# Local attention scores: plain float32 on 32x32 pieces of the array in place of stacked float32r parts

### What does this kernel compute?

```python
Qb = Q.reshape(Bx, H, nb, W, D)                              # W = 32, nb = 16, D = 8
Kw = jnp.concatenate([Kp[:, :, :-1], Kp[:, :, 1:]], axis=3)  # the block before and the own one
sc = jnp.einsum('bhnid,bhnjd->bhnij', Qb, Kw) / np.sqrt(D).astype(np.float32)
sc = jnp.where(mask[None, None], sc, -jnp.inf)
p = jax.nn.softmax(sc, axis=-1)
out = jnp.einsum('bhnij,bhnjd->bhnid', p, Vw)
```

### What does the change do?

The high and low parts, their stacks and the transfers for them are gone. Queries stay float32 and are spread over four heads by 4 multiplications per batch. A block of scores of one head is a float32 product with a contraction of 32 (the partitions of its head group) and 32 columns of weights, on one 32x32 piece of the array; a tile has 32 such products where it had 8. Two tiles of different head groups are issued in turn, product by product, into two banks. The order of tiles follows from that, and the pair waits for the bank of its second tile before its first product. The diff, cut to its core:

```diff
@@ names @@
-PARTS = ((0, 0), (0, 1), (1, 0), (1, 1))
-STACK = 16 * len(PARTS)
+TILES = tuple((g + i, half) for g in range(0, NG, 2) for half in range(2) for i in range(2))
@@ buffers @@
-        qpart, kpart = [sb(f"qpart{i}", [P, S], F32R) for i in range(2)], [sb(f"kpart{i}", [P, S], F32R) for i in range(2)]
-        kst = sb("kst", [P, NG, W + S], F32R)
-        qx = [sb(f"qx{g}", [P, NB, HG, W], F32R) for g in range(NG)]
+        k32 = sb("k32", [P, W + S])
+        qx = sb("qx", [P, HG, S])
@@ SyncE @@
-            def stack(dst, col, g, parts, order, done):
-                for i, part in enumerate(order):
-                    sp.dma_start(dst[W * i:W * i + W, g, col:col + S].bitcast(F32),
-                                 parts[part][W * g:W * g + W, :].bitcast(F32)).then_inc(done[g], 16)
-            stack_parts(0)
...
-                stack_parts(b + 1)
@@ GpSimd @@
-            nc.gpsimd.memset(kst[:, :, 0:W].bitcast(F32), 0.0).then_inc(kst_zero, 1)
-            pool.wait_ge(kst_zero, 1)
-            nc.gpsimd.tensor_copy(kst[:, :, 0:W], kst[:, :, 0:W].bitcast(F32)).then_inc(prep_pool, 1)
+            nc.gpsimd.memset(k32[:, 0:W], 0.0).then_inc(prep_pool, 1)
-            def split_queries(b):
...
-                nc.gpsimd.tensor_tensor(qpart[1][:, :], q32[:, :], qpart[0][:, :].bitcast(F32), ALU.subtract).then_inc(q_split, 1)
@@ ScalarE @@
                     evacuate(b + 1, "q", q32[:, :], bank[0][:, :], q_ready)
-                    evacuate(b + 1, "q", qpart[0][:, :], bank[0][:, :], q_ready)
-                    evacuate(b + 1, "k", kpart[0][:, :], bank[1][:, :], k_ready)
+                    evacuate(b + 1, "k", k32[:, W:W + S], bank[1][:, :], k_ready)
@@ VectorE @@
-            def split_keys(b):
-                dve.wait_ge(k_ready, b + 1)
-                nc.vector.tensor_tensor(kpart[1][:, :], bank[1][:, :], kpart[0][:, :].bitcast(F32), ALU.subtract).then_inc(k_split, 1)
-            def spread_queries(b, g):
-                dve.wait_ge(qst_in[g], STACK * (b + 1))
+            def spread_queries(b):
+                dve.wait_ge(q_ready, b + 1)
                 for h in range(HG):
-                    nc.vector.tensor_scalar(qx[g][:, :, h, :], qst[:, g, :].bitcast(F32).rearrange("p (n w) -> p n w", w=W),
-                                            c("hmask")[:, h:h + 1], None, ALU.mult).then_inc(q_spread, 1)
+                    nc.vector.tensor_scalar(qx[:, h, :], q32[:, :], c("hmask")[:, h:h + 1], None, ALU.mult).then_inc(q_spread, 1)
@@ VectorE transpose @@
-                j = k - NT
-                nc.vector.transpose(pT[:, j // 2, S * (j % 2):S * (j % 2) + S], ploc[:, k % 2, :]).then_inc(pT_ready, 1)
+                g, half = TILES[k - NT]
+                nc.vector.transpose(pT[:, g, S * half:S * half + S], ploc[:, k % 2, :]).then_inc(pT_ready, 1)
@@ VectorE scores_phase, mix_phase @@
-                if first(b):
-                    spread_queries(b, 0)
-                    if first(b) and k in range(NT, NSC - 2, 2):
-                        spread_queries(b, (k - NT) // 2 + 1)
...
-                    split_keys(b + 1)
                     spread_latents(b + 1)
+                if first(b + 1):
+                    spread_queries(0)
...
                     residual(b)
                     if nxt:
-                        spread_queries(b + 1, 0)
-                        spread_queries(b + 1, 1)
+                        spread_queries(b + 1)
                     normalise(b, 0, x1, x1, x1_ready)
-                if not first(b + 1):
-                    if nxt:
-                        spread_queries(b + 1, 2)
-                        spread_queries(b + 1, 3)
                     split_x1(b)
@@ TensorE @@
-                j = k - NT
-                g, half = j // 2, j % 2
-                if half == 0:
-                    pe.wait_ge(q_spread, D // HD * b + HG * (g + 1))
-                    pe.wait_ge(kst_in[g], STACK * (b + 1))
-                nc.tensor.matmul(ps[:, :], onehotb[:, :], wmaskb[:, S * half:S * half + S], start=True, stop=True)
+            def scores_of_two(b, k):
+                pe.wait_ge(p_ready, NSC * b + k - 2)
+                if k == NT:
+                    pe.wait_ge(q_spread, HG * b + HG)
+                    pe.wait_ge(k_ready, b + 1)
+                two = [(sbank[(k + i) % 4], *TILES[k - NT + i]) for i in range(2)]
+                for ps, g, half in two:
+                    nc.tensor.matmul(ps[:, :], onehotb[:, :], wmaskb[:, S * half:S * half + S], start=True, stop=True)
+                last = [None, None]
                 for u in range(UB):
-                    n = UB * half + u
-                    last = nc.tensor.matmul(ps[:, 2 * W * u:2 * W * u + 2 * W], qx[g][:, n, :, :].rearrange("p h w -> p (h w)"),
-                                            kst[:, g, W * n:W * n + 2 * W], start=False, stop=True, skip_group_check=True)
-                last.then_inc(s_full[k % 4], 1)
+                    for h in range(HG):
+                        for i, (ps, g, half) in enumerate(two):
+                            rows, n = slice(W * g, W * g + W), UB * half + u
+                            last[i] = nc.tensor.matmul(ps[W * h:W * h + W, 2 * W * u:2 * W * u + 2 * W], qx[rows, h, W * n:W * n + W],
+                                                       k32[rows, W * n:W * n + 2 * W], start=False, stop=True, skip_group_check=True)
+                for i in range(2):
+                    last[i].then_inc(s_full[(k + i) % 4], 1)
@@ TensorE scores_phase, latents @@
-                    scores(b, k)
+                    if k % 2 == 0:
+                        scores_of_two(b, k)
-                pe.wait_ge(k_split, b + 1)
+                pe.wait_ge(k_ready, b + 1)
```

More of the change, by code:

```diff
@@ L112, in layer @@
         plat = sb("plat", [P, NT, LH, NL])
-        with nc.sbuf_tensor("qst", [P, NG, S], F32R) as qst:
-            pass
         ploc, th, uu = sb("ploc", [P, 2, S]), sb("th", [P, S]), sb("uu", [P, S])
@@ L151, in layer @@
             "pooled", "q_ready", "k_ready", "gq_ready", "vs_ready", "v_ready"))
[L152 to L155, removed]
+        q_spread, gk_ready, gv_ready, t_ready = (sem(n) for n in (
+            "q_spread", "gk_ready", "gv_ready", "t_ready"))
         max_ready, p_ready, pT_ready, plT_ready = (sem(n) for n in ("max_ready", "p_ready", "pT_ready", "plT_ready"))
@@ L181, in _ @@
         def _(sp):
-            def stack(dst, col, g, parts, order, done):
-                for i, part in enumerate(order):
-                    sp.dma_start(dst[W * i:W * i + W, g, col:col + S].bitcast(F32),
-                                 parts[part][W * g:W * g + W, :].bitcast(F32)).then_inc(done[g], 16)
[L188 to L200, removed]
-                    if first(b):
-                        stack_queries(g)
-                    stack_keys(g)
             sp.dma_start(xTs[:, :], xT[0:P, :]).then_inc(xT_in, 16)
@@ L303, in mix_phase @@
             def mix_phase(b, nxt, ff):
-                if nxt:
-                    split_queries(b + 1)
                 if ff:
@@ L314, in mix_phase @@
                     normalise(b - 1)
-            split_queries(0)
             load_feed_forward()
@@ L718, in scores @@
                     pe.wait_ge(p_ready, NSC * b + k - 3)
[L719 to L723, removed]
-                j = k - NT
-                g, half = j // 2, j % 2
-                if half == 0:
-                    pe.wait_ge(q_spread, D // HD * b + HG * (g + 1))
-                    pe.wait_ge(kst_in[g], STACK * (b + 1))
-                nc.tensor.matmul(ps[:, :], onehotb[:, :], wmaskb[:, S * half:S * half + S], start=True, stop=True)
-                for u in range(UB):
-                    n = UB * half + u
-                    last = nc.tensor.matmul(ps[:, 2 * W * u:2 * W * u + 2 * W], qx[g][:, n, :, :].rearrange("p h w -> p (h w)"),
-                                            kst[:, g, W * n:W * n + 2 * W], start=False, stop=True, skip_group_check=True)
-                last.then_inc(s_full[k % 4], 1)
+                n = lats(k)
+                nc.tensor.matmul(ps[:, 0:LH * n], gqa[:, P * k:P * k + P], gka[:, :, 0:n], start=True, stop=True).then_inc(s_full[k % 4], 1)
+            def scores_of_two(b, k):
[7 more added lines that the diff above has]
+                last = [None, None]
+                for u in range(UB):
+                    for h in range(HG):
[5 more added lines that the diff above has]
+                    last[i].then_inc(s_full[(k + i) % 4], 1)
             def shift(b, k):
@@ L872, in latent_queries @@
             def latent_queries(b):
-                pe.wait_ge(q_ready, 2 * b + 2)
+                pe.wait_ge(q_ready, b + 1)
                 nc.tensor.matmul(bank[0][0:LD, :], wgqs[:, :], xTs[:, :], start=True, stop=True).then_inc(full["gq"], 1)
```

### What did one profiled run look like?

How to read it: one execution, slowest core, us unless ns; L and a number is a source line. 1 busy time by engine, 2 the same in 40 slices (tenths; PEclk the granted TensorE clock), 3 DMA queues, 4 the chain that set the end, 5 groups by cost and what they waited for, 6 DMA issues and landing times.

```text
span 292.0 us, 4617 instructions
## 1 busy us (share of the span) xinstructions
PE 241.5 (83%) x1673; PEld 173.5 (59%) x1673; DVE 193.5 (66%) x359; ACT 134.2 (46%) x256; POOL 77.4 (27%) x82
## 2 busy tenths in 40 slices
PE   2975889576364999999999999999999879869870
PEld 0535777133133886557788854677895457757660
DVE  1333786899980369886948897595799684275404
ACT  3130667501720367546936771685477151162530
POOL 6630871100200113127006330720523071003101
PEclk9995555879977589999999999999999997998997
DMA  5399320032430000033402003441010000000101
GB/s 153 91 316 269 96 83 0 1 97 66 100 100 4 0 0 2 18 92 90 105 24 60 13 0 84 105 101 34 2 37 0 2 2 0 0 3 0 36 0 36
DMA packets 13538, 16.23 MB, mean 56 GB/s; under 512 B 3120, under 2 KB 7808, under 8 KB 13520
## 3 DMA queue, kind: packets, MB, share of 16 engines
q1 hardware_dynamic: 12672, 13.03, 17.3%
q0 software_dynamic: 848, 2.96, 3.3%
HBM read 6.54 MB, written 1.05 MB: 26 GB/s over the span
## 4 chain that ended last, share of the span: by engine, by line
PE 58%; DVE 22%; issue 5%; SPq 5%; ACT 4%; DMA 4%; POOL 1%; POOLq 0%; ACTq 0%; DVEq 0%
PE bank L750 14%; PE bank L732 10%; PE bank L792 5%; PE bank L782 5%; DVE rrec L597 5%; DVE rrec L583 5%; PE bank L740 5%; SPq L185 3%; PE bank L729 3%; PE bank L808 3%; DMA kst<-kpart 3%; DVE qx L503 2%; PE bank L859 2%; PE bank L815 2%; PE bank L840 2%
## 5 line engine op out<-in xcount | busy, mean ns | idle before, releaser
L297 POOL TENSOR_TENSOR hl<-wraw,hh 128x512 fp32r<-128x512 f32 x24 | 31.7, 1328 | 78.3 <-ACT hh L383 78.3
L732 PE MATMUL bank<-kst,qx 128*128 128x64 f32 x256 | 47.8, 340 | 0.0
L541 DVE TENSOR_REDUCE nmax<-bank 128x8 fp32r<-128x512 f32 (+3 forms) x48 | 29.0, 615 | 27.8 <-PE bank L732 19.0
L732 PEld LDWEIGHTS bank<-kst,qx 128*128 128x128 f32 x256 | 44.1, 244 | 1.8
L750 PE MATMUL bank<-hh,whi 128*128 128x512 f32 x96 | 41.7, 435 | 0.4 <-POOL hl L297 0.3
L750 PE MATMUL bank<-hl,whi 128*128 128x512 f32 x96 | 38.8, 405 | 0.0
L417 ACT ACTIVATE wraw<-bank,scol 128x512 f32<-128x512 f32 x32 | 21.2, 685 | 26.7 <-PE bank L750 18.9
L503 DVE TENSOR_SCALAR qx<-qst,cst 128x512 fp32r<-128x512 f32 x64 | 31.0, 552 | 1.5 <-DMA qst<-qpart 1.5
L345 ACT ACTIVATE ploc<-bank 128x512 f32<-128x512 f32 x32 | 19.1, 596 | 20.4 <-PE bank L740 18.4
L281 POOL TENSOR_TENSOR veps<-var,eps 128x4 f32<-128x4 f32 x8 | 2.2, 274 | 91.2 <-DVE var L529 91.2
L740 PE MATMUL bank<-nmax,identr 128*128 128x512 f32 (+3 forms) x48 | 23.3, 511 | 2.5 <-DVE nmax L541 2.5
(11 more groups left out here) (125 smaller groups left out, 429.7 us busy)
## 6 DMA issues: line engine op xcount, KB each, us to landing
qst<-qpart SPq DMA_DIRECT2D x64, 64.0 KB, 2.0
kst<-kpart SPq DMA_DIRECT2D x64, 64.0 KB, 2.0
xTs<-xT SPq DMA_DIRECT2D x4, 256.0 KB, 2.8
wraw<-h1T POOLq DMA_DIRECT2D x1, 1024.0 KB, 7.3
wraw<-h2T POOLq DMA_DIRECT2D x1, 1024.0 KB, 10.1
xs<-x SPq DMA_DIRECT2D x4, 256.0 KB, 2.8
out<-yo SPq DMA_DIRECT2D x4, 256.0 KB, 2.3
pT<-const SPq DMA_DIRECT2D x1, 512.0 KB, 3.9
```

Source lines behind the costliest of these rows:

```text
L297: nc.gpsimd.tensor_tensor(hl[n][:, j, :], h32[n][:, j, :], hh[n][:, j, :].bitcast(F32), ALU.subtract).then_inc(hl_ready[n], 1)
L541: nc.vector.tensor_reduce(nmax[:, k, :], ps[:, 0:UB * n].rearrange("p (u n) -> p u n", n=n), AX.X, ALU.max, negate=True).then_inc(max_read ...
L732: last = nc.tensor.matmul(ps[:, 2 * W * u:2 * W * u + 2 * W], qx[g][:, n, :, :].rearrange("p h w -> p (h w)"), kst[:, g, W * n:W * n + 2 * ...
```

### How long did it take before?

| what | before |
|---|---|
| time, median of 3 (lowest to highest) | 296.3 us (294.58 to 297.18) |
| the profiled execution's own time | 293.8 us |
| its span | 292.0 us |
| mean granted clock of TensorE | 0.895 |
| TensorE busy | 241.5 us (83%) |
| VectorE busy | 193.5 us (66%) |
| ScalarE busy | 134.2 us (46%) |
| GpSimd busy | 77.4 us (27%) |
| packets of the DMA queue for the hardware's transfers | 12672, 13.03 MB |
| scores products (x256) | 47.8 us busy |
| spreading of queries on VectorE (x64) | 31.0 us busy |

### What was predicted before the run?

TensorE was taken to bound the kernel from the second batch on. First batch -8, between batches -4, mixes -1, scores phases +1.5, instructions +1 summed to -10.5 us: 286 us, range 277 to 299.

### Did it help?

The kernel now needs 0.81% more time.

The kernel after takes 297.7 us (median of 42 executions, 294.24 to 303.03), the kernel before 295.33 us (42, 291.99 to 299.72). The ratio is 1.0081, 95% interval 1.0059 to 1.0104: 0.8% slower. Ratios leave out executions more than 1.5% above the fastest of their kernel, and the profiled one of the kernel after is such an execution: it took 300.08 us, 2.4 us over the median, at a mean granted clock of 0.886, where those kept had 0.89 to 0.919. The profile of before comes from an execution of 293.8 us, 1.5 us under its median.

What follows compares the result with a forecast made beforehand.

Steps and rivals of the forecast that it cites:

- I add 1 us for the longer instruction stream: Whole kernel: the larger number of instructions was put at +1 us in the sum.
- two waits of about 0.5 us per scores phase: Repeated scores phases: a pair's second tile takes its bank one step earlier; net +1.5 us for three phases.
- The price of the products: Scores phases: 64 small products at 1.94 us, the local numerators' rate, so a pair costs what it did before.
- the gain of a phase by VectorE: Repeated scores phases: if two row pieces run side by side, VectorE caps the gain under 1.8 us each.
- The rival that I named: Pieces sharing columns don't overlap: 2 us more per pair, 8 per batch, near 320 us; slower by over 1%: 0.16.
- The first batch: First batch's scores phase: without stacks and 12 of 16 spreads, weights 5 us earlier, phase 3 us shorter; -8 us.
- From there to the next batch's scores: Between the first two batches: four of eight spreads by VectorE around the normalisation remain; about -4 us.
- The half microsecond per mix: Two repeated mixes: about 0.5 us each goes with the split of the keys; -1 us in all.

### Why the prediction failed

I forecast 286 us, 3.5% faster; the kernel became 0.8% slower (297.7 for 295.33 us). The main cause: with 1024 small products in place of 256, TensorE's instruction stream has become so long that the jump back of its loop stops the engine. It stood idle for 1.62 us at the jump and for 2.00 us after the round's first 29 records of products, and ran the next 12 us mostly at 1.2 GHz. With TensorE's loop alone written out, the same instructions took 292.05 us, 1.4% less than the kernel before, where the kernel with the loop took 297.48 us on the same chip; the second round fell from 61.8 to 55.9 us. The second cause, nearly as large, is that tiles issued in pairs wait for ScalarE: 2.2 us in each of the scores phases of batches 2 and 3, as measured with the loop written out. So even then the kernel is 1.4% ahead of the kernel before and not 3.5%.

That the jump makes the idle time is shown; that the engine lacks instructions there is a reading, since no row shows the fetch. The page "Runtime: NRT & Kernel Launch" of the Trainium skill, section "Instruction fetch mechanics", says that a taken branch whose target lies outside the window held stops the engine until that page is fetched. The traces agree: idle time at the jump where a round has 867 records of products and as many weight loads, none where it has 480 (four heads in one product) or 419 (the kernel before), and none without the jump.

Point by point:

- "I add 1 us for the longer instruction stream": this is the step that failed. The jump back cost 1.62 us of idle time at the end of the first round and 5.9 us in the second, 2.00 us idle and the rest the lower clock: 7.5 us in the profiled execution, 6.8 us in a second one (1.77 and 5.1 us), 5.4 us between the medians with and without the loop. The kernel before has 4.65 us of idle time put down to issue ahead of batch 1, but that isn't the loop's: TensorE loads a flag and branches there, and 4.11 us stay with the loop written out. What the kernel after adds at that branch is a break of 1.30 us after its first 29 records. The trace of before, idle-free at the jump back, was no proof for a stream with twice the records.
- The pairing was seen and mis-sized. I had two waits of about 0.5 us per scores phase, 3 us in three phases, and counted 1.5 us without naming what would win back the rest. With the loop written out and the clock full it is 2.2 us per phase (18.17 for 15.94 us, 18.19 for 15.97; with the loop kept batch 3 took 18.98, 0.53 of it idle time put down to issue): the masks wait 1.03 and 0.90 us for the exponential of the second bank, and two more waits follow, for ScalarE's copies of latents (0.58 and 0.46 us), as I read it because its work now comes in lumps. With the tiles issued singly none of the four is left in batch 3; in the kernel before with its tiles merely paired, three of them appeared (0.80, 0.90, 0.38 us in batch 3).
- The price of the products held, and that was in part luck. I took 1.94 us for 64 small ones from the local numerators, which lie on other pieces (128 rows by 32 columns); on 32x32 pieces in two row pieces they take 1.47 us. I capped the gain of a phase by VectorE at 1.8 us; the busy times that I used, 17.90 and 16.02, give 1.9, and no such gain came. The rival that I named, products that share columns and do not overlap, at 320 us (about 326 by its own terms), didn't come in this kernel. Something near it comes where the row pieces aren't alternated: 32 products of one tile took 1.10 us, two tiles 2.2 us. The page "TensorE: Matmul & The Clock Gate" of the Trainium skill, section "Part 3: Packing small matmuls", has weight loads overlap with running products only where the row group differs; the trace agrees, with 1.99 us for 8 products of 128 columns in one row piece and 2.00 us for 16 in two.
- The first batch gave 5.6 us, where I had 8: the weights came 4.2 us earlier (forecast 5), but then ScalarE ordered the batch, and TensorE waited 5.51 and 2.88 us for it. From there to the next batch's scores it was 2.8 us of 4.
- The half microsecond per mix didn't come: from the remote sums to the next masks, the second round took 37.81 us before and takes 37.77 us with the loop written out. The wait of 0.53 us for the keys' split did go, but the one for GpSimd's low parts at the start of the mix grew from 0.16 to 0.69 us.

The sum as measured in the profiles: -5.6 -2.8 up to batch 1, +3.4 for the first round (of it 1.6 the idle time at the jump), +8.0 for the second, +3.0 and +0.2 for the rest, +6.3 us between these two executions; 2.4 us between the medians.

### What carries over to other kernels?

Count the instructions of an engine beside its busy time: quartered products that cost no more in the array can still leave it idle behind a jump (here with 867 records of products in a round, not with 480), so where a loop on TensorE runs only two rounds, try it written out. Issuing tiles in pairs ties the bank of the second to the work that has just been issued; look at which exponential (or other reader) each new wait names and how long before it was started. And where small products share columns, alternate their row pieces.

### What did the runs show of the hardware?

- The break behind a jump falls at the same place in several kernels: after 29 records of products of the round's first tile or pair, paired or single, in both rounds of the kernel after (1.30 us in the first, which begins behind the branch on the flag, 2.00 us in the second). With the loop written out it stays behind that branch (1.85 us, after 32 records) and is gone in the second round. Batch 3, reached without a jump, ran its first 128 records without a break. Shorter ones come in straight-line code too: 0.53 us in batch 3 of the kernel after, 0.70 us within a pair of the written-out kernel.
- The lower clock came without a jump as well: with four heads in one product it fell at about 160 us of the trace, after a wait of 0.81 us, and in the kernel before with its tiles paired at about 237.6, after waits of 0.80 and 0.90 us. In the written-out kernel waits of 1.03 and 0.90 us left it at 1.00. Which pattern of waits brings it down stays open.
- Alternating between two row pieces raises the rate by half for 32x32 pieces and doubles it for 32x128: 64 products of 32x32 by 64 columns in 1.47 us against 2.2 us in one row piece, 16 of 32x128 in 2.00 us against 4.0.
- The small products lose less at the lower clock than they should by its ratio: 2.04 us against 1.47, while one tile's 32 in a single row piece go from 1.10 to 1.93 us.
